# Mix stage of a transformer block: the transposition of the normalised row and all that follows it one step later, the two weights of a token written straight into TensorE's columns

## What was changed

The lag of the transposition of `xn` goes from two steps to three on all engines, and everything that follows it (router matmul, routing parts, low-rank inputs, their transpositions and stores) moves one step with it. The number of steps grows by one. The tiles `w1` and `w2` are now views of `w_cols`, so that the two maxima write there themselves and two small copies go; the wait for TensorE's reading of `w_cols` moves from part 2 to part 1 of the routing.

```diff
--- before.py
+++ after.py
@@ -880,11 +880,12 @@
         coef = s.sb("coef", [P, 2, 2, 4])
         u1 = s.sb("u1", [P, BT, ER])
         small = {k: s.sb(k, [P, BT, E]) for k in ("logits", "centred", "expd", "probs", "equal", "cand", "hot1", "rest", "hot2", "twice1", "twice2", "delta")}
-        one = {k: s.sb(k, [P, BT]) for k in ("top", "total", "recip", "w1", "first1", "w2", "first2")}
+        one = {k: s.sb(k, [P, BT]) for k in ("top", "total", "recip", "first1", "first2")}
         zs = s.sb("zs", [P, 2, BT, P], F32R)
         z = zs[:, :, :, ER:2 * ER].bitcast(F32)
         masks = s.sb("masks", [P, 2, BT, P])
         w_cols = s.sb("w_cols", [P, P])
+        one["w1"], one["w2"] = w_cols[:, 0:BT], w_cols[:, BT:2 * BT]
         zT = s.sb("zT", [P, 2, 4, P])
         wT = s.sb("wT", [2 * BT, P])
         ps_cT = s.ps("ps_cT", [P, CT, P])
@@ -913,7 +914,7 @@
         waited = consts.waited
         block = s.block()
 
-        STEPS = range(-2, NT + 2 * BT + 2)
+        STEPS = range(-2, NT + 2 * BT + 3)
         PIECES = EarlyMix.PIECES
 
         def real(n):
@@ -961,7 +962,7 @@
                 if j is not None and j >= 2:
                     sp.wait_ge(piece_lo, 2 * (j - 1))
                     sp.dma_start(early.piece_slot(j), early.piece(j, w1, w2)[0]).then_inc(piece_loaded[j % 2], 16)
-                if t == NT + 3:
+                if t == NT + 4:
                     sp.wait_ge(x1_ready, NT)
                     sp.wait_ge(cT_in_psum, NT)
                     sp.wait_ge(o_done, NT)
@@ -974,12 +975,12 @@
                     sp.wait_ge(piece_lo, 2 * PIECES)
                     for k in range(2):
                         sp.dma_start(raw[k * ER:(k + 1) * ER].rearrange("p b f -> p (b f)"), b1_lora).then_inc(b1_loaded, 16)
-                b = batch(t, 12)
+                b = batch(t, 13)
                 if b is not None:
                     sp.wait_ge(w_out, b + 1)
                     sp.dma_start(w_rows[:, b * BT * P:(b + 1) * BT * P].rearrange("k (t p) -> k t p", p=P), wT[:]).then_inc(wT_stored, 16)
                 for h in range(2):
-                    b = batch(t, 12 + h)
+                    b = batch(t, 13 + h)
                     if b is not None:
                         for k in (2 * h, 2 * h + 1):
                             m = b * BT + k
@@ -1037,8 +1038,8 @@
         @block.scalar
         def _(act):
             def step(t):
-                a, c = t + 2, t - 2
-                b = batch(t, 8)
+                a, c = t + 2, t - 3
+                b = batch(t, 9)
                 if b is not None:
                     act.wait_ge(centred_ready, b + 1)
                     nc.scalar.activation(small["expd"][:], small["centred"][:], ACT.Exp).then_inc(exp_ready, 1)
@@ -1080,14 +1081,14 @@
                     act.wait_ge(xT_lo, c + 1)
                     nc.scalar.dma_start(xnT_tiles[c].rearrange("p a c k -> p (a c k)"),
                                  xnT[:, c % 2].rearrange("p a c k -> p (a c k)").bitcast(F32)).then_inc(xnT_stored[c % 2], 16)
-                b = batch(t, 11)
+                b = batch(t, 12)
                 if b is not None:
                     act.wait_ge(w_in_psum, b + 1)
                     if b >= 1:
                         act.wait_ge(wT_stored, 16 * b)
                     nc.scalar.activation(wT[:], ps_z[0:2 * BT, w_slot(b), 0], ACT.Copy).then_inc(w_out, 1)
                 for h in range(2):
-                    b = batch(t, 11 + h)
+                    b = batch(t, 12 + h)
                     if b is not None:
                         for k in (2 * h, 2 * h + 1):
                             m = b * BT + k
@@ -1095,7 +1096,7 @@
                             if m >= 2:
                                 act.wait_ge(z_stored[k % 2], 16 * (m // 2))
                             nc.scalar.activation(zT[:, k % 2], ps_z[:, z_slot(b, k)], ACT.Copy).then_inc(z_out, 1)
-                b = batch(t, 10)
+                b = batch(t, 11)
                 if b is not None:
                     act.wait_ge(hots_ready, b + 1)
                     if b >= 1:
@@ -1146,6 +1147,8 @@
                     V.tensor_tensor(S["centred"][:], S["logits"][:], wide(O["top"]), ALU.subtract).then_inc(centred_ready, 1)
                     return
                 if part == 1:
+                    if b >= 1:
+                        dve.wait_ge(w_in_psum, b)
                     dve.wait_ge(exp_ready, b + 1)
                     link(V.tensor_reduce(O["total"][:], S["expd"][:], AX_X, ALU.add))
                     link(V.reciprocal(O["recip"][:], O["total"][:]))
@@ -1162,13 +1165,10 @@
                     link(V.scalar_tensor_tensor(S["rest"][:], S["hot1"][:], -2.0, S["probs"][:], ALU.mult, ALU.add))
                     return
                 if b >= 1:
-                    dve.wait_ge(w_in_psum, b)
                     dve.wait_ge(masks_ready, b)
 
                 V.tensor_scalar(S["twice1"][:], S["hot1"][:], 2.0, None, ALU.mult)
                 link(V.tensor_scalar(S["twice2"][:], S["hot2"][:], 2.0, None, ALU.mult))
-                V.tensor_copy(w_cols[:, 0:BT], O["w1"][:])
-                V.tensor_copy(w_cols[:, BT:2 * BT], O["w2"][:])
                 V.tensor_tensor(w_sum[:, b * BT:(b + 1) * BT], O["w1"][:], O["w2"][:], ALU.add)
                 V.tensor_tensor(S["delta"][:], S["twice2"][:], S["twice1"][:], ALU.subtract).then_inc(hots_ready, 1)
                 assert links[0] == LINKS, links
@@ -1187,21 +1187,21 @@
                 nc.vector.tensor_tensor(zs[:, :, :, ER:2 * ER], z, zs[:, :, :, 0:ER].bitcast(F32), ALU.subtract).then_inc(z_ready, 1)
 
             def step(t):
-                a, c = t + 2, t - 2
+                a, c = t + 2, t - 3
                 if real(c):
                     dve.wait_ge(xT_hi, c + 1)
                     nc.vector.tensor_tensor(xnT[:, c % 2, 1], ps_xT[:], xnT[:, c % 2, 0].bitcast(F32), ALU.subtract).then_inc(xT_lo, 1)
                 if real(a):
                     dve.wait_ge(cT_hi, a + 1)
                     nc.vector.tensor_tensor(cT[:, a % 2, 1], ps_cT[:], cT[:, a % 2, 0].bitcast(F32), ALU.subtract).then_inc(cT_lo, 1)
-                b = batch(t, 11)
+                b = batch(t, 12)
                 if b is not None:
                     moved_low(b)
-                b = batch(t, 10)
+                b = batch(t, 11)
                 if b is not None:
                     moved_parts(b)
                 for part in range(3):
-                    b = batch(t, 7 + part)
+                    b = batch(t, 8 + part)
                     if b is not None:
                         route(b, part)
                 if real(t + 1):
@@ -1217,7 +1217,7 @@
         @block.tensor
         def _(pe):
             def step(t):
-                a, d, c, e = t + 2, t + 1, t - 2, t - 3
+                a, d, c, e = t + 2, t + 1, t - 3, t - 4
                 if real(c):
                     pe.wait_ge(xn_ready, c + 1)
                     if c >= 1:
```

## The computation

```python
x = x + layernorm(attention(layernorm(x)))            # N = 4096 rows, C = 512, 16 heads
xn = layernorm(x)                                      # the normalised row of this study
probs = softmax(xn @ W_r.T + b_r)                      # 8 experts
w_topk, idx_topk = top_k(probs, 2)                     # a token's two weights
base1 = xn @ W1.T + b1                                 # F = 2048
u1 = einsum('nd,erd->ner', xn, A1)                     # 8 experts, rank 8
for k in range(2):
    oh = one_hot(idx_topk[:, k], 8)
    h = gelu(base1 + (u1 * oh) @ B1 * 2)
    y = h @ W2.T + b2 + (einsum('nf,erf->ner', h, A2) * oh) @ B2 * 2
    res = res + w_topk[:, k] * y
out = x + layernorm(res)
```

## Where the time went without the edit

| quantity | before |
| --- | --- |
| median of three runs | 2204.2 us |
| the profiled execution | 2201.51 us |
| its span in the profile | 2199.7 us |
| TensorE busy over the span | 2052.7 us (93%) |
| VectorE, ScalarE, GpSimd busy | 1590.2, 1140.7, 978.7 us |

### One profiled run, no edit

The page is one execution under the profiler, slowest core; times in us unless marked ns, Lnnn a source line. Parts: engine busy times, 40 slices in busy tenths (PEclk is TensorE's granted clock), DMA queues, the critical chain, the costliest instruction groups (busy, mean ns, idle before and its releaser), DMA issues. The chain is left out here.

```text
span 2199.7 us, 41399 instructions
## 1 busy us (share of the span) xinstructions
PE 2052.7 (93%) x14952; PEld 1714.9 (78%) x14952; DVE 1590.2 (72%) x3465; ACT 1140.7 (52%) x2301; POOL 978.7 (44%) x1451
## 2 busy tenths in 40 slices
PE   6999976999999999979996999999999999999997
PEld 5777754776767676658885988898899998898896
DVE  6676746999999999837884666666666666666665
ACT  4434331666666666646665444444444544444443
POOL 3555432999999999978771000000000000000001
PEclk9999995999999999989997999999999999999998
DMA  6555457544454444238876011111111111111101
GB/s 210 183 179 186 149 184 171 132 118 131 118 129 120 124 126 120 79 91 296 310 281 215 2 58 55 57 58 58 49 58 58 38 35 58 54 58 58 52 22 34
DMA packets 145404, 248.26 MB, mean 113 GB/s; under 512 B 18224, under 2 KB 70512, under 8 KB 145072
## 3 DMA queue, kind: packets, MB, share of 16 engines
q1 hardware_dynamic: 135984, 220.45, 34.3%
q10 hardware_dynamic: 9216, 25.17, 2.9%
HBM read 146.31 MB, written 96.63 MB: 110 GB/s over the span
## 5 line engine op out<-in xcount | busy, mean ns | idle before, releaser
L646 POOL TENSOR_TENSOR b_p_lo<-b_prob 128x512 f16<-128x512 f32 (+3 forms) x736 | 594.2, 845 | 52.5 <-ACT b_prob L671 52.5
L671 ACT ACTIVATE b_prob<-b_ps_second 128x512 f32<-128x512 f32 (+3 forms) x768 | 376.6, 491 | 180.9 <-PE b_ps_second L788 154.1
L1522 ACT ACTIVATE k_raw<-e_ps_h,k_b_sb 128x256 f32<-128x256 f32 x512 | 241.0, 471 | 418.7 <-PE e_ps_h L1651 418.6
L1639 PEld LDWEIGHTS e_ps_h<-k_w,f_w 128*128 128x128 f32 x3072 | 398.2, 188 | 28.1 <-issue 4.8
L1639 PE MATMUL e_ps_h<-k_w,f_w 128*128 128x256 f32 x3072 | 404.3, 280 | 4.9 <-PEq L34 4.4
L1672 PE MATMUL e_ps_y<-f_w,e_h_hi 128*128 128x512 f32 x1024 | 363.4, 395 | 0.0
L788 PE MATMUL b_ps_second<-b_qT,b_kT 128*128 128x512 f32 (+3 forms) x768 | 326.4, 425 | 6.6 <-DMA b_qT<-b_stage 6.4
L1572 DVE TENSOR_TENSOR k_raw<-k_raw,k_x_in 128x256 f32<-128x256 f32 x256 | 107.7, 421 | 303.2 <-ACT k_raw L1522 303.2
L95 POOL TENSOR_TENSOR e_coef<-e_mean_var,k_norm_consts 128x1 f32<-128x1 f32 x32 | 8.8, 274 | 704.3 <-DVE e_mean_var L1609 704.3
L1531 ACT ACTIVATE e_h_hi<-k_raw 128x256 fp32r<-128x256 f32 (+1 forms) x512 | 266.6, 521 | 84.4 <-DVE k_raw L1574 84.4
L802 PEld LDWEIGHTS b_ps_ctx<-b_v,b_prob 128*128 128x128 bf16 x2304 | 183.1, 98 | 157.5 <-POOL b_p_lo L646 64.4
(11 more groups left out here) (155 smaller groups left out, 3566.9 us busy)
## 6 DMA issues: line engine op xcount, KB each, us to landing
qk_cols<-a_qk_sb SPq DMA_DIRECT2D x128, 256.0 KB
b_qT<-qk_cols SPq DMA_DIRECT2D x192, 128.0 KB, 3.2
b_kT<-qk_cols SPq DMA_DIRECT2D x192, 128.0 KB, 3.5
xnT_tiles<-c_xnT ACTq DMA_DIRECT2D x32, 512.0 KB, 4.6
k_w<-xnT_tiles SPq DMA_DIRECT2D x16, 1024.0 KB, 5.2
v_rows<-a_v_sb SPq DMA_DIRECT2D x32, 388.0 KB, 6.1
b_v<-v_rows SPq DMA_DIRECT2D x16, 776.0 KB, 4.7
a_x_sb<-x SPq DMA_DIRECT2D x16, 512.0 KB, 5.6
```

The source lines that it names most:

```text
L646: nc.gpsimd.tensor_tensor(p_lo[:, r, :w], prob[:, r, :w], high_half(r)[:, :w], ALU.subtract).then_inc(lo_by_pool, 1)
L671: nc.scalar.activation(prob[:, n % RP, :w], ps_second[:, n % SB, :w], ACT.Exp, scale=SCALE).then_inc(exp_ready, 1)
L1522: nc.scalar.activation(h[:, f % 2, k], ps_h[:, bank(t, f), 0:G], ACT.Gelu_apprx_tanh, bias=b1_sb[:, f:f + 1]).then_inc((h0_ready, h1_ready ...
L1639: nc.tensor.matmul(ps_h[:, b, 0:G], wts.w1[:, w_, c, cols], xT[:, u, :, x_, c], start=first, stop=False, skip_group_check=True)
```

## On the chip

The edit hardly moved the run time (+0.18%).

| quantity | before | after |
| --- | --- | --- |
| median, 18 runs each | 2203.23 us | 2208.11 us |
| lowest and highest | 2201.73, 2208.61 us | 2204.81, 2211.95 us |
| the profiled execution's span | 2199.7 us | 2206.1 us |

The ratio of after to before is 1.0018, with a 95% interval of 1.0011 to 1.0024: the change makes the kernel about 4 us slower by this ratio (2.4 to 5.3), where a gain of 6 us had been forecast.

What follows compares the result with a forecast made beforehand. The prediction took TensorE's instruction stream to bound the mix phase (busy 76.32 of 80 us). It summed 9 us of waits won minus 3 us at the end to 6 us won, forecasting 2198.2 us, range 2191 to 2205 us.

Steps and rivals of the forecast that it cites:

- The waits for the normalised row would go: Mix phase, 985 to 1158 us: TensorE's nine waits before the transposition, 13.3 us together, should go with a whole step between.
- Two thirds of them, 9 us, would be won: Mix phase: of 13.3 us of TensorE's waits about a third is taken back for other engines and queues, leaving 9 us won.
- The added step at the end would cost 3 us: Tail behind the last output projection: one more tile's transposition (1.03 us) and router product (1.58, up to 2.75), charged 3 us.
- Part of the added work would fall into TensorE's idle time: Tail: TensorE is busy for only 19.34 of the last 35 us, so part of the added work falls into idle time.
- The two copies are worth less than half a microsecond: Routing on VectorE: the two copies gone win less than half a microsecond in the tail and nothing elsewhere.
- The strongest way to the other side: Waits return elsewhere in the chain, the tail pays some 5 us, kernel 2209 us; slower by over 0.2% had chance 0.11.

## Review

### Why the prediction was wrong

The kernel became about 4 us slower mainly because of the step that the longer lag adds behind the last row: it cost 2.4 us in the profile of the changed kernel, and 3.5 and 4.7 us in those of two other kernels that also had it. The longer lag won nothing in the body of the mix phase to pay for it.

**The waits for the normalised row would go.** Right: 13.3 us in nine waits before the change, none after it.

**Two thirds of them, 9 us, would be won.** This is the step that failed: the body won nothing. From the first context transposition to the last row's normalisation it took 193.34 us before and 193.08 after, and TensorE was idle for as long as before: 12.9 and 12.4 us between the normalisations of rows 7 and 31. The forecast took TensorE's stream for what bounds the phase, saw VectorE and GpSimd (64 of 80 us busy each) close behind it, and took back a third of the waits for them; what had to be taken back was all.

TensorE's waits told where TensorE met the pace, not what set it. What sets it, as the waits and the program read, is the ring in which each step's layer norms hang together: VectorE takes the statistics of the product as nearly its last work of a step, GpSimd makes the coefficients, ScalarE normalises, GpSimd adds the residual, and VectorE takes the statistics of the sum before it can enter the next step. TensorE starts a step earlier now, but this only fills the ring's own waiting. The waits between 985 and 1158 us, of the kernel before:

```profile
POOL c_coef L1007 <- DVE c_mean_var L1122: 20.8, 13, 2.1
ACT c_x L1070 <- POOL c_coef L1012: 20.6, 12, 3.1
...
DVE c_stats L1120 <- PE c_ps_o L1242: 6.9, 7, 2.0
DVE c_stats L1120 <- POOL c_x L1028: 4.4, 7, 2.0
```

and of the kernel after:

```profile
ACT c_x L1071 <- POOL c_coef L1013: 30.4, 21, 3.1
POOL c_coef L1008 <- DVE c_mean_var L1123: 18.1, 11, 2.1
DVE c_stats L1121 <- POOL c_x L1029: 16.4, 14, 2.3
...
DVE c_stats L1121 <- PE c_ps_o L1242: 0.2, 1, 0.2
```

VectorE no longer waits for TensorE's product (6.9 us became 0.2). It waits for GpSimd's sum instead (4.4 became 16.4), ScalarE waits longer for GpSimd's coefficients (20.6 became 30.4), and TensorE gets its waits back from VectorE and ScalarE (10.8 us in all). The sign was in the profile before: GpSimd waited 20.8 us for VectorE's statistics and ScalarE 20.6 us for the coefficients, while none of the three engines was near full.

The test was to leave most of VectorE's routing out, with both lags. The last normalisation then came 10.4 to 10.9 us sooner, at 182.44 us with the lag of two and 182.67 with three, and TensorE's idle time between rows 7 and 31 fell from 12.9 to 4.7 us with the lag of two. So it is shown that VectorE's routing holds back the pace and that the distance between the row and its transposition does not. That GpSimd's and ScalarE's parts of the ring hold it too is read from the waits; no run made either of them shorter. Nor does it show that the ring alone counts: TensorE was busy for 91% of the same stretch (130.14 of 142.99 us), so a schedule that leaves its work and its clock as they are could not have won more than its 12.9 us of idle time there.

**The added step at the end would cost 3 us.** About right. The last row's transposition has to wait for the whole delayed step of the tile before it: it starts 3.38 us after the row's normalisation before and 6.22 us after it with the change, and the experts start 28.53 and 30.88 us after it. The kernels that end in the order of the kernel before had 3.4 us to the transposition in all four profiles, those with the added step 6.2 to 7.8 in all four; with the routing in place the experts started after 28.3 to 28.5 us in three profiles of the first kind, and after 30.9, 32.0 and 33.2 us in three of the second. With the lag of two in the body and only the end in the order of the changed kernel, the time rose by a factor of 1.0013 (1.0004 to 1.0022), 2.9 us, without any longer lag in the body; with the routing left out, the two lags' medians were 3.4 us apart. The intervals of 1.0013 and of the whole change's 1.0018 overlap. Whether another microsecond comes from elsewhere can't be told: with the lag of three and the two copies put back the body took 195.75 us in one profile, 2.4 more than before, but that was the slowest of seven executions, and the changed kernel itself had 193.08.

**Part of the added work would fall into TensorE's idle time.** No sign of it: behind the last transposition the stretch to the experts stayed as long, 25.15 us before and 24.66 after, and 24.9 to 25.4 us in the four other profiles with the routing, with either end. The delay of the last transposition is passed on whole to within half a microsecond, although TensorE is busy for only about half of the last stretch. That the 3 us still came out near the mark is partly luck: they were added up from one transposition and one router product, with something taken off for idle time. In the changed kernel TensorE still waits for VectorE for 0.83 us after the last row's normalisation and then works on the batch for 2 us, before it comes to the transposition of the tile before.

**The two copies are worth less than half a microsecond.** Nothing speaks against it: with the maxima written into TensorE's columns alone, the ratio is 1.0003 (0.9994 to 1.0013), no effect that can be measured.

**The strongest way to the other side** (the waits return elsewhere in the same chain since VectorE's routing steps set the pace, a step of some 5 us is paid at the end, and the kernel takes 2209 us) is what happened, with its end put somewhat too high. The time of 2209 us lies in the band of over 0.2% slower, which had been given a chance of 0.11; the measured ratio of 1.0018 lies just short of it, in the band within 0.2%, which had been given 0.29.

### What to carry to other kernels

An engine's wait names where it meets the pace, not who sets it. Before a wait is counted as won, follow the chain through the other engines to the same point of the next step: when each of them waits for the next although none is full, a longer lag may only move the wait, as it did here, while less work in the chain moved the pace. A longer lag also has a price, paid here in all four profiles that had it: one more delayed step between the last input and whatever the next phase needs.

### What the runs showed of the hardware

VectorE's small operations that read two tensors in SBUF take up to seven times as long when GpSimd works on its large ones. The timeline of the kernel after, in the body (start, duration, engine, line):

```profile
1075.05 0.19 DVE L1159 TENSOR_TENSOR c_equal<-c_probs,c_w_cols 128x32 f32<-128x32 f32 x1
1075.23 1.30 POOL L1029 TENSOR_TENSOR c_x<-c_x,k_x_in 128x512 f32<-128x512 f32 x1 [1.03 <-ACT c_x L1071]
1075.27 1.30 DVE L1160 TENSOR_TENSOR c_cand<-c_equal,c_iota_sb 128x32 f32<-128x32 f32 x1
...
1076.48 1.28 POOL L1019 TENSOR_TENSOR f_w<-k_raw,f_w 128x512 fp32r<-128x512 f32 x1
1076.61 0.19 DVE L1161 TENSOR_REDUCE c_first<-c_cand 128x4 f32<-128x32 f32 x1
1076.83 0.98 DVE L1162 TENSOR_TENSOR c_hot<-c_iota_sb,c_first 128x32 f32<-128x32 f32 x1
```

The product with `iota` starts just behind GpSimd's addition and ends with it (1.30 us, where its shortest instance took 0.191); the reduction, which reads one tensor, takes 0.19 us beside GpSimd's next operation; the comparison, with two inputs again, ends with GpSimd's operation at about 1077.8. All instances of the product, in the kernel before and then in the kernel after (duration in ns: least, median, greatest):

```profile
L1157 DVE TENSOR_TENSOR c_cand<-c_equal,c_iota_sb x16: 191/192/1220, 1021.4 to 1180.2; 128x32 f32<-128x32 f32 x16
```

```profile
L1160 DVE TENSOR_TENSOR c_cand<-c_equal,c_iota_sb x16: 191/1154/1303, 1027.2 to 1183.7; 128x32 f32<-128x32 f32 x16
```

The Trainium skill, page "GPSIMD Engine Reference", section "Key points", says that GpSimd shares its SBUF interfaces with VectorE and that they contend on VectorE instructions with two SBUF inputs or in a 2-port mode; the durations above agree. So VectorE's busy time in the ring holds time of this kind, which no list of waits shows. No run took this contention away, so its share of the ring's pace stays open.

TensorE's granted clock fell within the body after some short waits. In the kernel after TensorE waited 0.96 us at 1069.4 and 0.29 us at 1070.4 us, and the stretches around it show:

```profile
1064.00:1068.00 4.00, 4.00 (x26) 3.49 (x25) 2.51 (x6) 3.52 (x8) 3.84 (x8) 1.00 0.73 236
1068.00:1072.00 4.00, 2.75 (x18) 2.40 (x18) 3.79 (x10) 2.94 (x6) 3.84 (x9) 0.85 0.74 268
1072.00:1076.00 4.00, 4.00 (x17) 3.37 (x16) 3.28 (x10) 3.51 (x5) 2.66 (x8) 0.72 0.84 255
1076.00:1080.00 4.00, 4.00 (x34) 3.83 (x33) 3.57 (x8) 0.88 (x2) 2.51 (x5) 1.00 1.02 397
```

A granted clock of 0.72 (third column from the end) means that part of the stretch ran at 1.2 instead of 2.4 GHz; a transposition of four blocks then took 1.06 us instead of 0.63. The kernel before had such stretches too, after waits of 1.71 us (up to 1035.3) and 1.40 us (up to 1131.2), so they tell nothing of the change. The length of the wait alone does not decide it: in the kernel before a wait of 1.70 us up to 1083.9 left the granted clock at 1.00, as did waits of 0.98 and 0.29 us at 1119.8 and 1120.8 in the kernel after. Such stretches may be one reason why single profiles differ by some microseconds; this was not tested.
